# Key bias seeded in PSUM, two products moved to ScalarE, keys and values laid out in pairs

## What was changed

ScalarE writes the key bias into ps_proj (`seed_bias`) and the projection accumulates onto it (`start=False`), after eight start-up transposes that write these banks once (`set_written_bits`). The bias add and kx go; VectorE transposes straight from PSUM. `output_weights` and `residual_input` go from GpSimd to ScalarE, where batch e's are made in turn e. keyT, key_k, val and val_k change from [row, element] to [pair, row, element of the pair]; key_q keeps its layout.

```diff
-        kx = sb("kx", NB, NU, H, D)
-        keyT = sb("keyT", NB, NR, H)
+        keyT = sb("keyT", NB, HP, NR, PAIRS)          # PAIRS = 2, HP = H // PAIRS
         key_q = sb("key_q", NB, NR, NU, H)
-        key_k = sb("key_k", NB, NR, NA, H)
-        val = sb("val", NU, NR, D)
-        val_k = sb("val_k", NA, NU, NR, D)
+        key_k = sb("key_k", NB, NA, HP, NR, PAIRS)
+        val = sb("val", NU, HP, NR, PAIRS)
+        val_k = sb("val_k", NA, NU, HP, NR, PAIRS)
...
+            def set_written_bits():
+                for b in range(NB):
+                    for t in range(4):
+                        last = nc.tensor.matmul(ps_proj[:, b, t * P:(t + 1) * P], ident[:, :], ident[:, :],
+                                                is_transpose=True, start=(t == 0), stop=(t == 3), skip_group_check=True)
+                last.then_inc(bits_set, 1)
...
             def project(e, b):
                 pe.wait_ge(x_in[e % 2], dma_done(e, 2))
                 pe.wait_ge(wk_ready, after(e, 1, 1))
-                if e >= 1:
-                    pe.wait_ge(kx_ready, after(e - 1, 2, b + 1))
+                pe.wait_ge(bias_ready, after(e, 1, 1))
...
                         last = nc.tensor.matmul(ps_proj[:, b, u * F:(u + 1) * F], xT[e % 2][:, k, t * P:(t + 1) * P],
-                                                w_k[e % 2][:, k, :], start=(k == 0), stop=(k == KC - 1))
+                                                w_k[e % 2][:, k, :], start=False, stop=(k == KC - 1), skip_group_check=True)
...
-                                key_k[:, b, r].rearrange("p a j -> p (a j)"), start=True, stop=True)
+                                key_k[:, b, :, :, r].rearrange("p a x l -> p (a x) l"), start=True, stop=True)
...
-                                    val_k[:, :, u, c * NQ + q], start=True, stop=True)
+                                    val_k[:, :, u, :, c * NQ + q], start=True, stop=True)
...
+            set_written_bits()
             demodulation_sums(0)
...
+            def seed_bias(e):                         # ScalarE
+                if e >= 1:
+                    act.wait_ge(val_ready, after(e - 1, 2, 2))
+                    act.wait_ge(keyT_ready, after(e - 1, 2, 2))
+                else:
+                    act.wait_ge(k_bias_in, 16)
+                    act.wait_ge(bits_set, 1)
+                nc.scalar.activation(ps_proj[:, :, :].rearrange("p b (u f) -> p (b u) f", u=NU),
+                                     k_bias[:, :].unsqueeze(1).to_broadcast([P, TILES, F]), ACT.Copy).then_inc(bias_ready, 1)
...
+            def output_weights(e):                    # ScalarE, from GpSimd
...
+                    last = nc.scalar.activation(w_o[e % 2][:, k, :], wT[:, 1, k, :], ACT.Copy, scale=style[:, 1, k, e:e + 1])
+            def residual_input(e):                    # ScalarE, from GpSimd
...
+                    last = nc.scalar.activation(xb[e % 2][:, m, :], xT[e % 2][:, m, :], ACT.Identity, bias=o_bias[:, m:m + 1])
+                last.then_inc(xb_ready, 1)
...
-                    last = nc.scalar.activation(key_k[part, b, :, a, :], keyT[part, b], ACT.Copy)
+                    last = nc.scalar.activation(key_k[part, b, a], keyT[part, b], ACT.Copy)
...
+            seed_bias(0)
             demodulation_root(0)
...
             spread_keys(0, 1)
+            seed_bias(1)
             for e in range(B + 1):
...
                 if e + 1 < B:
                     spread_keys(e + 1, 0)
+                if e < B:
+                    output_weights(e)
+                    residual_input(e)
                 if e >= 1:
                     hidden(e - 1)
                 if e + 1 < B:
                     spread_keys(e + 1, 1)
                 if e < B:
                     evacuate_attT(e)
+                if e + 2 < B:
+                    seed_bias(e + 2)
...
-                    last = nc.gpsimd.tensor_tensor(key_q[:, b, :, u, :], keyT[:, b],
-                                                   bit_mask[:, u:u + 1].unsqueeze(2).to_broadcast([P, NR, H]), ALU.mult)
+                    last = nc.gpsimd.tensor_tensor(key_q[:, b, :, u, :].rearrange("p r (x l) -> p x r l", l=PAIRS), keyT[:, b],
+                                                   bit_mask[:, u:u + 1].unsqueeze(2).unsqueeze(3).to_broadcast([P, HP, NR, PAIRS]),
+                                                   ALU.mult)
...
             place_queries(0, 0)
             place_queries(0, 1)
-            residual_input(0)
-            output_weights(0)
             for e in range(B):
                 adapter_weights(e)
                 if e + 1 < B:
-                    residual_input(e + 1)
-                    output_weights(e + 1)
                     place_queries(e + 1, 0)
                     place_queries(e + 1, 1)
...
             def keys(e, b):
                 dve.wait_ge(proj_mm, after(e, 2, b + 1))
-                nc.vector.tensor_tensor(kx[:, b].rearrange("p u h d -> p u (h d)"),
-                                        ps_proj[:, b, :].rearrange("p (u f) -> p u f", u=NU),
-                                        k_bias[:, :].unsqueeze(1).to_broadcast([P, NU, F]), ALU.add).then_inc(kx_ready, 1)
-                dve.wait_ge(kx_ready, after(e, 2, b + 1))
...
-                nc.vector.transpose(keyT[:, b].rearrange("p r h -> p h r"),
-                                    kx[:, b].rearrange("p u h d -> p h u d")).then_inc(keyT_ready, 1)
+                nc.vector.transpose(keyT[:, b].rearrange("p x r l -> p x l r"),
+                                    ps_proj[:, b, :].rearrange("p (u h d) -> p h u d", u=NU, h=H)).then_inc(keyT_ready, 1)
...
-                    nc.vector.transpose(val[:, u].rearrange("p r d -> p d r"),
-                                        kx[:, :, u].rearrange("p b j d -> p d b j")).then_inc(val_ready, 1)
+                    nc.vector.transpose(val[:, u].rearrange("p x r l -> p x l r"),
+                                        ps_proj[:, :, u * F:(u + 1) * F].rearrange("p b (j d) -> p d b j", d=D)).then_inc(val_ready, 1)
```

More of the change, by code:

```diff
@@ L20 @@
 NB = NU = 2
+PAIRS = 2
+HP = H // PAIRS
 NT = 2
@@ L133, in build @@
         style_mm = sem("style_mm")
+        bits_set = sem("bits_set")
         cond_mm = sem("cond_mm")
@@ L150, in build @@
         adapter_ready = sem("adapter_ready")
-        kx_ready = sem("kx_ready")
+        bias_ready = sem("bias_ready")
         proj_mm = sem("proj_mm")
@@ L203, in place_values @@
                     part = slice(a * 32, (a + 1) * 32)
-                    sp.dma_start(val_k[part, a].rearrange("p u r d -> p (u r d)"),
-                                 val[part].rearrange("p u r d -> p (u r d)")).then_inc(val_k_placed, 16)
+                    sp.dma_start(val_k[part, a].rearrange("p u x r l -> p (u x r l)"),
+                                 val[part].rearrange("p u x r l -> p (u x r l)")).then_inc(val_k_placed, 16)
             def store_out(e):
@@ L447, in place_probs @@
                 last.then_inc(probsT_ready, 1)
+            def output_weights(e):
+                if e == 0:
+                    act.wait_ge(style_ready, 2)
+                if e >= 2:
+                    act.wait_ge(oproj_mm, after(e - 2, 2, 2))
+                for k in range(KC):
+                    last = nc.scalar.activation(w_o[e % 2][:, k, :], wT[:, 1, k, :], ACT.Copy, scale=style[:, 1, k, e:e + 1])
+                last.then_inc(wo_ready, 1)
+            def residual_input(e):
+                act.wait_ge(x_in[e % 2], dma_done(e, 2))
+                if e >= 2:
+                    act.wait_ge(x1_ready, after(e - 2, 2, 2))
+                for m in range(KC):
+                    last = nc.scalar.activation(xb[e % 2][:, m, :], xT[e % 2][:, m, :], ACT.Identity, bias=o_bias[:, m:m + 1])
+                last.then_inc(xb_ready, 1)
             def spread_keys(e, b):
@@ L500, in _ @@
             nc.gpsimd.memset(eps_bias[:, :], EPS).then_inc(eps_ready, 1)
-            nc.gpsimd.memset(key_k[:, :, :, :, :], 0.0).then_inc(keys_zero, 1)
-            nc.gpsimd.memset(val_k[:, :, :, :, :], 0.0).then_inc(vals_zero, 1)
+            nc.gpsimd.memset(key_k[:, :, :, :, :, :], 0.0).then_inc(keys_zero, 1)
+            nc.gpsimd.memset(val_k[:, :, :, :, :, :], 0.0).then_inc(vals_zero, 1)
             pool.wait_ge(adapter_in_sb, 16)
@@ L518, in adapter_weights @@
                                         ALU.add).then_inc(adapter_ready, 1)
[L520 to L538, removed]
             def place_queries(e, b):
@@ L687, in _ @@
             dve.wait_ge(wk_in, 16)
-            dve.wait_ge(k_bias_in, 16)
             key_weights(0)
```

## The computation

```python
def modulated_linear(x, s, aff_w, aff_b, w, b):
    style = s @ aff_w.T + aff_b
    w_mod = w[None, :, :] * style[:, None, :]
    demod = rsqrt(sum(w_mod * w_mod, axis=2) + EPS)
    return einsum('bni,boi->bno', x, w_mod * demod[:, :, None]) + b

kx = modulated_linear(x, s, k_aff_w, k_aff_b, k_w, k_b).reshape(B, N, H, D)   # 8, 512, 16, 16
A = softmax(einsum('bnhd,bnjd->bnhj', kx, kx) / sqrt(D), axis=-1)
out = einsum('bnhj,bnjd->bnhd', A, kx).reshape(B, N, F)
x = x + modulated_linear(out, s, o_aff_w, o_aff_b, o_w, o_b)
w_down = down_project[None] * dg[:, None, :] + db[:, None, :]       # dg, db, ug, ub = conditions @ ...
w_up = up_project[None] * ug[:, None, :] + ub[:, None, :]
x = x + relu(x @ w_down) @ w_up + x
```

## The kernel as it stood

| what | value |
|---|---|
| time, median of 3 (lowest to highest) | 178.81 us (176.96 to 178.97) |
| the profiled execution: its time, its span | 178.27 us, 176.5 us |
| busy: PE / VectorE / ScalarE / GpSimd | 141.2 / 138.3 / 87.0 / 101.2 us |
| mean granted TensorE clock | 0.968 |
| chain of waits: PE / VectorE / issue / ScalarE / GpSimd | 41 / 26 / 13 / 8 / 8% |
| VectorE kx (bias add), 16 of 128x512 | 10.9 us, 683 ns each |
| VectorE val transposes, 16 of 128x512 | 15.7 us, 1041 ns each |
| GpSimd xb, w_o | 24.9 us, 14.6 us |
| issue to landing, load of x / of rows | 5.4 / 5.0 us |

### Profiler output for the unedited kernel

The page is one execution under the profiler, slowest core; times in us unless marked ns, Lnnn a source line. Parts: engine busy times, 40 slices in busy tenths (PEclk is TensorE's granted clock), DMA queues, the critical chain, the costliest instruction groups (busy, mean ns, idle before and its releaser), DMA issues.

```text
span 176.5 us, 5836 instructions
## 1 busy us (share of the span) xinstructions
PE 141.2 (80%) x2534; PEld 99.9 (57%) x2534; DVE 138.3 (78%) x191; ACT 87.0 (49%) x146; POOL 101.2 (57%) x105
## 2 busy tenths in 40 slices
PE   0899276974998699969969899869797998688960
PEld 0897165854475558645756567546665685445630
DVE  0244746599498999999979999999799999977332
ACT  3321866248156646654654565356626663842300
POOL 8800999739088647955693649473938294800000
PEclk9999967898899999999999999999999999999998
DMA  5910098004700069008700591059104300440113
GB/s 172 352 42 0 13 279 241 30 4 88 254 4 6 2 143 292 36 4 216 247 2 4 121 315 32 4 134 295 37 4 106 136 6 0 93 149 4 58 65 119
DMA packets 6906, 18.10 MB, mean 103 GB/s; under 512 B 1113, under 2 KB 1241, under 8 KB 6881
## 3 DMA queue, kind: packets, MB, share of 16 engines
q1 hardware_dynamic: 6448, 16.69, 32.1%
q10 hardware_dynamic: 432, 1.05, 1.7%
HBM read 9.31 MB, written 4.22 MB: 77 GB/s over the span
## 4 chain that ended last, share of the span: by engine, by line
PE 41%; DVE 26%; issue 13%; ACT 8%; POOL 8%; DMA 2%; DVEq 0%; POOLq 0%
PE ps_att L348 10%; PE ps_proj L283 10%; POOL key_q L546 6%; DVE att_n L660 5%; ACT key_k L456 5%; PE ps_att L325 5%; PE ps_scores L309 4%; PE ps_scores L298 4%; DVE keyT L607 3%; DVE kx L599 3%; DVE row_max L622 3%; DVE out_sb L682 2%; DVE val L615 2%; DMA style_sb<-in_style 2%; PE ps_adapter L375 2%
## 5 line engine op out<-in xcount | busy, mean ns | idle before, releaser
L456 ACT ACTIVATE key_k<-keyT 32x512 f32<-32x512 f32 x64 | 40.2, 627 | 26.7 <-DVE keyT L607 26.2
L546 POOL TENSOR_TENSOR key_q<-keyT,bit_mask 128x512 f32<-128x512 f32 x32 | 34.3, 1096 | 28.0 <-DVE keyT L607 23.3
L537 POOL TENSOR_SCALAR xb<-xT,adapter_sb 128x512 f32<-128x512 f32 x16 | 24.9, 1567 | 23.5 <-DVE x1T L673 23.5
L283 PE MATMUL ps_proj<-w_k,xT 128*128 128x256 f32 x128 | 33.9, 413 | 0.0
L298 PE MATMUL ps_scores<-key_k,key_q 128*32 128x64 f32 x1024 | 19.5, 233 | 14.7 <-POOL key_q L546 10.9
L348 PE MATMUL ps_att<-attT,w_o 128*128 128x512 f32 x64 | 30.5, 620 | 0.2
L283 PEld LDWEIGHTS ps_proj<-w_k,xT 128*128 128x128 f32 x128 | 25.4, 208 | 4.0
L298 PEld LDWEIGHTS ps_scores<-key_k,key_q 128*32 128x32 f32 x1024 | 17.0, 118 | 18.3 <-POOL key_q L546 15.2
L444 ACT ACTIVATE probsT<-ps_scores,bit_mask 128x512 f32<-128x512 f32 x32 | 19.4, 688 | 9.2 <-PE ps_scores L309 9.2
L325 PE MATMUL ps_att<-val_k,probsT 128*32 128x64 f32 x1024 | 16.8, 220 | 4.5 <-issue 3.5
L348 PEld LDWEIGHTS ps_att<-attT,w_o 128*128 128x128 f32 x64 | 12.0, 198 | 13.5 <-issue 13.3
(11 more groups left out here) (56 smaller groups left out, 162.2 us busy)
## 6 DMA issues: line engine op xcount, KB each, us to landing
xT<-in_x SPq DMA_DIRECT2D x8, 512.0 KB, 5.4
val_k<-val SPq DMA_DIRECT2D x32, 128.0 KB, 2.4
out<-out_sb SPq DMA_DIRECT2D x16, 256.0 KB, 2.5
row_bc<-batch_rows SPq DMA_DIRECT2D x8, 448.0 KB, 5.0
adapter_sb<-in_adapter ACTq DMA_DIRECT2D x1, 513.0 KB, 8.5
wT<-in_wT ACTq DMA_DIRECT2D x2, 256.0 KB, 4.6
style_sb<-in_style SPq DMA_DIRECT2D x1, 262.0 KB, 3.5
k_bias<-in_k_b SPq DMA_DIRECT2D x1, 128.0 KB, 6.9
```

Of the source, the lines that this page charges most:

```text
L283: last = nc.tensor.matmul(ps_proj[:, b, u * F:(u + 1) * F], xT[e % 2][:, k, t * P:(t + 1) * P], w_k[e % 2][:, k, :], start=(k == 0), stop= ...
L456: last = nc.scalar.activation(key_k[part, b, :, a, :], keyT[part, b], ACT.Copy)
L537: last = nc.gpsimd.tensor_scalar(xb[e % 2][:, m, :], xT[e % 2][:, m, :], o_bias[:, m:m + 1], None, ALU.add)
L546: last = nc.gpsimd.tensor_tensor(key_q[:, b, :, u, :], keyT[:, b], bit_mask[:, u:u + 1].unsqueeze(2).to_broadcast([P, NR, H]), ALU.mult)
```

## Measured

The kernel now needs 12.6% more time.

The changed kernel takes 206.33 us in the median of five runs (200.63 to 209.33) against 178.76 us before; the ratio is 1.126 (95% interval 1.119 to 1.134), slower.

The account below looks back on a forecast made before the run. The prediction took a wait loop through the loads as the bound, 19.4 to 19.7 us a batch against 18.1: +7 over five periods. With start +1.9 and some 2, less 1.5 to 3 at the end, about +8: 187 us (179 to 194).

Parts of the forecast that it names:

- wait loop through the loads: From xb through both loads, w_k and the next softmax shifts: 19.4 to 19.7 us a batch against 18.1, +7 us.
- What the change frees: On VectorE, no bias add and four transposes a batch going from 1.05 towards 0.68 us: 2.8 us a batch.
- that case: Rows land before VectorE finishes its values, loop not gated: 16.3 us a batch, 167 us; faster was given 0.10.
- The turn's compute part: From w_k to the next x load's issue: 5.1, 3.6, 0.7, 2.5 and 1.9 us, together 13.8.
- the load's term: From the issue of x to w_k: issue of both loads about 0.6 us and landing 5.0, together 5.6.
- the clock: PE, idle some 3 us ahead of the probability transposes, may get a lower clock, lengthening the loop; no size given.
- the start: ScalarE waits for k_bias and seeds ahead of the first root, +1.9 us; first gated w_k some 2 us later.
- the end: After the last gated rows, the shorter work gives back about 1.5 to 3 us.

## Afterwards

### Why the prediction was right in its direction and too low in its size

The prediction said 187 us (179 to 194), and slower; the measured median is 206.33 us, and the shortest execution, 200.63 us, is outside the range too. The trace read below is of an execution of 206.42 us; an execution of some 201 us lacks about 5 us of the misses, and no trace shows which.

**The main cause, as predicted.** The prediction had a wait loop through the loads, and it is there. The output-bias sum xb (x plus the output bias) went from GpSimd, one batch ahead, to ScalarE in the same batch. The load of x waits for xb, the load of the batch's rows is issued behind it in the same queue, VectorE's key weights wait for the rows, and the next batch's softmax waits for VectorE. VectorE idles 37.5 us of the 204.6 us span there, where before it had not idled at all. Two runs show it from either side: the same kernel with the rows' load issued ahead of the x load takes 169.85 us (0.944 of before), and the kernel before with only xb and the weights w_o moved to ScalarE takes 200.74 us (1.112). ScalarE's longer list is not the cause: it is as long in the 169.85 us kernel.

**What the change frees.** The prediction put it at 2.8 us of VectorE a batch, from 1.05 us transposes going towards 0.68. They measured 0.72 (keys) and 0.68 (values). VectorE's busy time fell by 30.8 us, 8 more than eight times 2.8, since the normalising product att_n went from 18.7 to 10.3 us once GpSimd did less. With the loop open (the rows' load first, or xb and w_o back on GpSimd) the turns, one batch each, take 16.2 to 16.4 us, where the prediction had 16.3, and the kernel 169.85 and 168.76 us, where it had 167 for that case. TensorE, busy for 96.2 of 100 us with the rows' load first, sets that turn.

**The turn's compute part.** From w_k to the issue of the next x load the prediction's terms add up to 13.8 us. In the two turns in which the TensorE clock was at full after the wait it measured 13.84 us.

**The steps that failed: the load's term and the clock left out of the sum, and beside them the start and the end.** The prediction took 5.6 us from the issue of x to w_k, out of a landing of 5.0 us before. It measured 6.9 us on average (5.7 to 7.9), 1.3 us more in each turn, 6.7 us in all. The landing was taken from the kernel before, where in the loop the four copies of the values into val_k are issued ahead of both loads and the next ones 12.6 us or more behind. In the changed kernel the four copies are issued 0.5 to 1.6 us behind the rows' load, since xb comes as late as val does. With those copies held back until the rows were in, the landing fell from 6.3 to 4.7 us, the whole term to 5.1 us and the time to 191.36 us (1.076). With the copies in flight but the rows' load moved ahead of the x load, both still waiting for xb, the landing was 4.5 us and the time 186.56 us (1.049). So it took the x load ahead and the copies close behind together to delay the rows; how they do it is not shown. The Trainium skill, DMA: Bandwidth & Descriptors (Queues, rings and completion order), says that a ring takes descriptors in order but that a later one may finish ahead of an earlier one. No run here shows which transfer finished first; the runs show that standing ahead of the copies did not keep the rows' landing short.

**The clock.** The prediction named a lower TensorE clock as something that "would lengthen" the loop and gave it no price. Three of the five turns began with the granted clock at the lower level, 1.2 GHz, after TensorE had waited 4.5, 3.6 and 5.5 us for the exponentials, which come behind the gated w_k. In two of them the compute part is 16.41 and 15.98 us instead of 13.84; in the first it is 14.06, though that turn has no out_sb yet, 1.2 us less to do. Over the five turns the compute parts add up to 74.1 us, 5.1 us more than five times 13.8. The windows show it (start:end, length, busy time of PE, PEld, DVE, ACT, POOL, granted clock, DMA share, GB/s), two stretches at the lower clock and one at the full one:

```profile
54.00:57.00 3.00, 2.99 (x12) 2.78 (x13) 2.58 (x4) 1.84 (x4) 0.00 (x0) 0.51 0.00 0
74.00:78.00 4.00, 3.06 (x12) 2.79 (x13) 3.52 (x6) 2.53 (x5) 0.00 (x0) 0.50 0.00 0
99.00:102.00 3.00, 2.79 (x20) 2.31 (x23) 2.78 (x5) 2.25 (x5) 0.00 (x0) 1.00 0.00 0
```

Predicted 13.8 + 5.6 = 19.4 us a turn; measured 14.8 + 6.9 = 21.8. The Trainium skill, TensorE: Matmul & The Clock Gate (What's actually happening), has the lower clock as the state of rest and activity as what lifts it; the trace agrees, since the lower level comes after the waits for the rows and the kernel with the rows' load first, which has no such waits, has a granted clock of 1.00 from 45 to 145 us.

**Start and end.** The prediction had the first gated w_k, the first that waits for its rows in the loop, 3.9 us later than before (1.9 and 2); it came 8.7 us later. The first square root on ScalarE was 1.54 us late (9.42 us against 7.88; 1.9 were predicted). The sixteen matmuls of the first projections then took 6.62 us instead of 5.25, with a granted clock of 1.00 recorded in both; with the rows' load first they took 5.25 again, and why they differ is open. By the next key projection the delay was 3.9 us (33.12 against 29.25), and 4.8 more came up to the gated w_k, where 2 were predicted; the first rows alone needed 7.1 us from issue to w_k. At the end the prediction expected 1.5 to 3 us back; the part behind the last gated w_k was 2.8 us longer (46.0 against 43.2), with one more key projection at the lower clock (3.62 us instead of 1.89). With the rows' load first this part took 43.5 us, so nothing comes back there even with the loop open; why is not shown. The misses at the start and the end, 4.8 and some 5 us, together weigh as much as that of the five turns (16.6 us against 7).

### What to carry to other kernels

When a product moves to another engine, ask not only who needs it but which waits name its semaphore: here a load in a DMA queue waited for its buffer to be read, the moved product was its last reader, and everything issued behind that wait came late too. Put a load that is needed soon ahead of one whose wait is late. A DMA's landing time holds only for the neighbours it had in its trace: price it anew when its issue moves next to other copies, and where a new wait lets TensorE stand idle in each turn, put the lower clock into the sum and not behind it.

### What the runs showed of the hardware

- TensorE at the lower level did eight 128x128 transposes in 1.97 us instead of 1.09 and a key projection in 3.62 us instead of 1.89. The idle time just ahead doesn't decide the level alone: in the kernel before with only the two products moved, a wait of 2.18 us was followed by the lower clock (granted 0.52, the transposes in 1.90 us) and one of 3.05 us by the full one (granted 1.00, 1.09 us).
- VectorE's transposes with an output stride of 16 elements took 1.04 to 1.06 us, and 0.68 to 0.72 us with a stride of two and the input in PSUM. The two were changed together, so which of them does it was not tried. The Trainium skill, SBUF — State Buffer (Door 1: The DMA port swizzle), says that accesses which leave a 16-byte line each time pay for it; the output strides, 64 and 8 bytes, fit that, but with the input changed as well the rows don't prove it.
- w_k, which has SBUF inputs only, took 0.48 us each where GpSimd was idle (changed kernel, 481 ns) and 0.98 us where GpSimd was busy all the while (the rows' load first, 981 ns); the normalising product att_n took 1.21 us before, 0.98 us with xb and w_o on GpSimd and 0.69 us without them. The Trainium skill, GPSIMD Engine Reference (Specifications), says that GpSimd shares its SBUF interfaces with VectorE and that VectorE's instructions with two SBUF inputs contend; these rows agree. So part of VectorE's shorter time in the changed kernel comes from GpSimd doing less. With the rows' load first, w_k doesn't stand in the chain of waits from 80 to 117 us, though it takes twice as long: there TensorE was the limit.
